# One feed-forward quantising instruction of 2048 columns becomes two of 1024, with a relu and a square between them

### What is the reference?

```python
def activation_quant(x):
    scale = 127.0 / jnp.clip(jnp.max(jnp.abs(x), axis=-1, keepdims=True), EPS, None)
    return jnp.clip(jnp.round(x * scale), -128.0, 127.0) / scale
...
gate = bit_linear(x, w_gate)
up = bit_linear(x, w_up)
activated = up * jnp.square(jax.nn.relu(gate))
activated = subln(activated, subln_weight)
return bit_linear(activated, w_down)          # quantises `activated` by row
```

### What does the change do?

The quantising in two halves.

The instruction of 2048 columns becomes two of 1024. In turns 2 to 15 the first half stands where the whole was, ahead of the relu and square of chunk 3, and the second behind them; in turn 1 both come behind them. The signal is now raised twice a tile, and GpSimd's integers wait for both.

```diff
-    s_a32, s_a8, s_dn, s_fin = (sig(n) for n in ("a32", "a8", "dn", "fin"))
+    s_a8, s_dn, s_fin = (sig(n) for n in ("a8", "dn", "fin"))
+    s_a32 = sig("a32", 2)
...
-        def quantise(t, r):
-            wait(act, s_qs, t, 1)
-            act.activation(act_w[r], act_w[r], ACT.Identity, bias=m.magic[:, 0:1], scale=qs[:]).then_inc(s_a32.sem, 1)
+        def quantise(t, r, part):
+            if part == 0:
+                wait(act, s_qs, t, 1)
+            half = act_w[r][:, part * HF:(part + 1) * HF]
+            act.activation(half, half, ACT.Identity, bias=m.magic[:, 0:1], scale=qs[:]).then_inc(s_a32.sem, 1)
...
             elif after:
-                quantise(t - 1, 1 - r)
+                quantise(t - 1, 1 - r, 0)
             relu(t, 3)
             if after and not last:
-                quantise(t - 1, 1 - r)
+                quantise(t - 1, 1 - r, 0)
+            if after:
+                quantise(t - 1, 1 - r, 1)
             square(t, 2, r)
...
         def integers(t, r, read):
-            wait(pool, s_a32, t, 1)
+            wait(pool, s_a32, t, 2)
...
-        wait(pool, s_a32, NT - 2, 1)
+        wait(pool, s_a32, NT - 2, 2)
```

### Where does the old version spend its time?

One profiled execution on the slowest core, in us unless ns is written; L12 is line 12 of the kernel. 1 busy time (PEld: TensorE's weight loads), 2 busy tenths in 40 slices (PEclk: granted clock), 3 DMA queues, 4 the chain that ended last, 5 costly groups with the idle time before them and its releaser, 6 DMA issues.

```text
span 625.3 us, 9834 instructions
## 1 busy us (share of the span) xinstructions
PE 583.8 (93%) x2618; PEld 325.7 (52%) x2618; DVE 474.0 (76%) x879; ACT 456.0 (73%) x788; POOL 375.7 (60%) x344
## 2 busy tenths in 40 slices
PE   6699999999999999979999999999779999999996
PEld 5334454536353643457777777775234444444443
DVE  3628778787777875555787879987799988888874
ACT  1273767767767666348889888988888888888892
POOL 1042626272634445546777777875788788878862
PEclk9999999999999997999999999999999999999999
DMA  8794346646465637035665665653163543643421
GB/s 298 235 265 93 79 109 194 134 168 134 168 135 168 159 131 173 26 97 176 157 194 172 178 182 154 197 157 117 44 102 76 116 112 75 127 101 75 109 59 69
DMA packets 84797, 86.23 MB, mean 138 GB/s; under 512 B 42720, under 2 KB 58592, under 8 KB 84768
## 3 DMA queue, kind: packets, MB, share of 16 engines
q1 hardware_dynamic: 84768, 85.89, 50.9%
HBM read 51.71 MB, written 4.28 MB: 90 GB/s over the span
## 4 chain that ended last, share of the span: by engine, by line
PE 28%; DVE 14%; issue 7%; ACT 5%; POOL 1%; DVEq 1%; DMA 0%; POOLq 0%
PE ps L843 23%; DVE toep L1489 3%; DVE mb L1493 3%; PE ps L1271 2%; DVE st L1416 2%; ACT kv L1334 1%; ACT kv L1336 1%; DVE x_all L1411 1%; PE ps L1316 1%; ACT big L1353 1%; PE ps L1257 1%; POOL big L1620 1%; DVE bm L1509 0%; DVE cf L1442 0%; ACT asq L1344 0%
## 5 line engine op out<-in xcount | busy, mean ns | idle before, releaser
L843 PE MATMUL ps<-kv,toep 128*128 128x288 f32 x640 | 158.6, 410 | 3.9 <-DVE big L888 2.6
L843 PEld LDWEIGHTS ps<-kv,toep 128*128 128x128 f32 x640 | 121.6, 191 | 40.3 <-issue 6.2
L1271 PE MATMUL ps<-wt,xqt 128*128 128x512 bf16 x512 | 118.4, 379 | 13.4 <-DVE toep L1489 13.4
L771 POOL TENSOR_TENSOR pts<-big 128x512 f32<-128x512 f32 x64 | 84.9, 1334 | 52.8 <-ACT big L484 52.7
L484 ACT ACTIVATE big<-ps,kscale 128x512 f32<-128x512 f32 x128 | 85.3, 687 | 37.1 <-PE ps L286 34.4
L1620 POOL TENSOR_TENSOR big<-toep,wst 128x512 f32<-128x512 f32 x64 | 83.1, 1299 | 19.4 <-DVE toep L1489 19.1
L1271 PEld LDWEIGHTS ps<-wt,xqt 128*128 128x128 bf16 x512 | 48.0, 98 | 76.0 <-DVE toep L1489 17.2
L286 PE MATMUL ps<-qx,kx 128*128 128x512 f32 x128 | 75.3, 613 | 7.0 <-DMA qx<-kv 5.2
L831 POOL TENSOR_TENSOR kv<-ctx 128x768 f32<-128x768 f32 (+1 forms) x32 | 52.8, 1649 | 30.6 <-PE ps L843 24.1
L896 DVE TENSOR_REDUCE qo<-big 128x2048 f32 (+1 forms) x30 | 67.8, 2259 | 0.0
L647 DVE RECIPROCAL yt<-ps 128x256 f32<-128x256 f32 (+1 forms) x24 | 54.8, 2285 | 16.4 <-PE ps L308 16.4
(11 more groups left out here) (136 smaller groups left out, 961.2 us busy)
## 6 DMA issues: line engine op xcount, KB each, us to landing
qx<-kv SPq DMA_DIRECT2D x128, 128.0 KB, 2.4
wst<-in_wall SPq DMA_DIRECT2D x12, 1024.0 KB, 6.7
wst<-in_wall SPq DMA_DIRECT2D x48, 256.0 KB, 3.6
toep<-krows SPq DMA_DIRECT2D x32, 256.0 KB, 3.5
ctx<-in_ctxt SPq DMA_DIRECT2D x32, 192.0 KB, 2.6
qo<-in_xt SPq DMA_DIRECT2D x8, 512.0 KB, 4.0
out_y<-ot SPq DMA_DIRECT2D x16, 256.0 KB, 2.9
conv_part<-qo SPq DMA_DIRECT2D x14, 256.0 KB, 2.8
```

The costliest lines, as they stand in the source:

```text
L771: nc.gpsimd.tensor_tensor(pts[:, n % 6, :], pt[:, 0, kv, gp * C:(gp + 1) * C], pt[:, 1, kv, gp * C:(gp + 1) * C], ALU.add).then_inc(s_ps.s ...
L843: mm = pe.matmul(m.ps[:, LB * r + lb, :].rearrange("p (b s) -> p b s", s=WIDE)[:, :, 0:PAIRS], m.toep[r][:, d * P:(d + 1) * P], m.kv[r][:, ...
L1271: mm = pe.matmul(bank[:, n % 2, :], xqt[r][:, k, :], wt[:, k, n * C:(n + 1) * C], start=(k == 0), stop=(k == CK - 1))
```

### How fast was the old version?

| | us |
|---|---|
| median of 3 runs | 627.32 (626.79 to 628.92) |
| the profiled execution's own time | 627.1 |
| its span | 625.3 |
| TensorE matmul busy | 583.8 (93%) |
| VectorE busy | 474.0 (76%) |
| ScalarE busy | 456.0 (73%) |
| GpSimd busy | 375.7 (60%) |
| the quantising, line 1353 | 15 times, 2.093 each, 11.3 of idle time before them, until VectorE's scale (line 1513) |
| GpSimd's integers, line 1628 | 14 times, 1.903 each |

### What was predicted before the run?

The prediction took a ring of dependences, no single engine, to bound the feed-forward loop. Loop losses of 2.8 to 4 us, about 1 in each of four earlier turns, 0.6 in turn 14, less 0.85, gave +7.5: 634.8 us, range 630.5 to 639.5.

### Did it help?

The edit cost 1.2% of the run time.

The changed kernel took 636.61 us (636.09 to 637.17, 4 runs) against 628.12 before (626.79 to 629.70, 4 runs): ratio 1.0125, interval 1.0106 to 1.0145. Timed once more, beside other runs of the kernel before, it took 635.48 against 629.09: ratio 1.0095, interval 1.0062 to 1.0128. It is slower by about 1%.

A forecast was written before the change was run, and what follows sets the result against it.

The forecast's parts named there:

- The path that it named, through GpSimd: GpSimd's rounding needs both halves and precedes the weighing the next maximum needs; 0.83 us of slack, overrun by 0.6.
- The split itself: ScalarE's quantising: two halves cost up to 0.37 us more than one piece; 0.25 us taken.
- GpSimd's ring: Chain from quantising through GpSimd's rounding and weighing and VectorE's maximum to the next quantising: 12.0 us per turn against 11.65.
- The step on the wait that goes: VectorE's product of chunk 3: relu starts about 0.9 us earlier, so its 0.72 us wait for ScalarE goes.
- the prediction's strongest case for a gain: GpSimd has more slack, all 13 turns gain VectorE's 0.72 us, time 618 us; faster by over 0.3% given 0.07.
- The ring's length: Feed-forward loop: GpSimd's rounding comes about 1.4 us later, making the ring 12.0 us per turn against 11.65.
- the loss in the loop's eight turns: Feed-forward loop: each of eight turns loses 0.35 to 0.5 us, 2.8 to 4 in all.
- The term that was mis-sized: The four turns ahead of the loop, with less else to do: perhaps 1 us lost each, an estimate.
- Turn 14: Turn 14 of the feed-forward: a loss of about 0.6 us.
- The last, where the weighing has no integers ahead of it: Last turn, where the weighing goes ahead of the rounding: a gain of 0.85 us.

### Why was the prediction right, and where its sum was off?

The prediction said 634.8 us, 7.5 above before; measured were 8.5 and 6.4 us in the two comparisons, and 6.20 in the part of the trace that the change touches, from the first quantising in the feed-forward to the end. The path that it named, through GpSimd, is the one that the runs show; one size of its sum and one path beside it were off.

**The main cause.** The change takes a wait of VectorE away and lengthens a ring, a chain of work that comes back to its own start one turn later, until that ring sets the turn. GpSimd runs its instructions in program order, and its integers of the tile before, which need both halves, stand ahead of its weighing of chunk 3, which the next row maximum needs. With the second half behind the relu and the square, the integers start 3.70 us after the quantising begins and no longer 2.28; 1.90 us of integers and 1.3 us of weighing follow, and the turns of the loop take 12.05 us, all but the last, against a mean of 11.65. With the integers moved behind the weighing and ScalarE left as changed, the kernel took 629.46 us against 628.97 before, and 5.04 of the 6.20 us in the feed-forward came back. That order is no gain by itself: the same move in the kernel before took 631.34 us, and its feed-forward 2.0 us more.

**The split itself.** The prediction took 0.25 us for a second instruction. Two halves in a row measured 0.28 more than one piece. But the prediction let this act in GpSimd's ring alone, and there it had one path too few: with both halves ahead of the relu, so that the split alone was left, the row maximum waited for GpSimd no longer than before (1.9 us in all), and the kernel still took 633.10 us against 628.97, 3.54 us more in the feed-forward. There the start-up goes through ScalarE's relu, and VectorE's wait for chunk 3 grows from 0.72 to 1.01 us. The 3.54 and the 5.04 overlap and are not to be added: the first is the split without the ring through GpSimd, the second is that ring taken out with the split left in. A piece of 2048 columns takes 2.09 us and one of 1024 takes 1.23, so a column costs 0.84 ns and an instruction some 0.37 us that doesn't shrink with it; of two in a row only 0.28 us of the second's shows. The Trainium skill, "ScalarE: Activation LUTs", section "Step-by-step: what each stage is for", gives 0.833 ns an element whatever the function; the trace agrees, with 0.84.

**The step on the wait that goes.** It was said that the 0.72 us in which VectorE waited for chunk 3 would go. It did: the product starts without a wait. What it is worth in the sum was not worked out ahead, and it is little. ScalarE too runs in program order, and between the scale and the relu of the next tile's chunk 0 it has the same work to do in either order, plus one start-up. In the kernel before, where the quantising began at 503.71, that relu is

```profile
507.46 0.58 ACT L1334 ACTIVATE kv<-ps 128x512 f32<-128x512 f32 x1
```

so it came 3.75 us after it; in the changed kernel it comes 4.03 us after (513.15 - 509.12). So VectorE, early at chunk 3, waits up to 0.96 us at the next chunk 0, and its products' waits for ScalarE add up to 15.0 us in the feed-forward, where they were 14.0. Even with the integers behind the weighing, most pairs of turns took 23.49 us, 0.19 more than before. This is where the gain that the early relu seems to offer went; it is also why the prediction's strongest case for a gain, 618 us by a free 0.72 us in each turn, did not come.

**The ring's length.** The integers were to come 1.4 us later and come 1.42 later (3.70 - 2.28). The ring through them was put at 12.0 us a turn and measured 12.05, and the loss in the loop's eight turns at 2.8 to 4 us. By the timelines of both kernels the eight intervals from one quantising to the next lost 0.64, 0.16, 0.64, 0.17, 0.66, 0.17, 0.64 and 0.96, in sum 4.04 us. The losses alternate since before the turns took 11.4 and 11.9, and the new ring, longer than either, takes the same 12.05 for both. The eighth is apart: it took 9.94 us before and takes 10.90.

**The term that was mis-sized.** The four turns ahead of the loop were put at 1 us each. They lost 0.64, 0.67, 0.67 and 0.28, in sum 2.26 and not 4. The first three are shorter than the loop's in either kernel, 11.15 before and 11.8 after: from the maximum to the next quantising they take 4.92 us (480.33 to 485.25 in the changed kernel) where the loop takes 5.14, so the new ring is shorter there too. The fourth took 11.76 before, as the loop's longer turns. Turn 14 was put at 0.6 and lost 0.74. The last, where the weighing has no integers ahead of it, was put at a gain of 0.85, and the stretch from the last quantising to the end took 0.89 us less. With 0.05 in turn 1 these make up the 6.20. The prediction's own terms add up to 6.55 to 7.75 us; its 7.5 takes the loop at 3.75, near the upper end. So its terms come 1.3 us too high against the part of the trace that they describe, and that the whole time came near it owes something to luck: 2.3 and 0.2 us of the two measured differences are not in the 6.20.

**What stays open.** The first comparison's interval (1.0106 to 1.0145) lies just above the 6.20 us, which are 1.0%; the second (1.0062 to 1.0128) holds it. In the six profiled runs the stages ahead of the feed-forward's first quantising vary by 5.3 us. TensorE, busy for 422 of the 447.5 us of that stretch in the kernel before, was granted 0.99 of full speed there in the three runs that were early and 0.98 in the three that were late. Early were the kernel before and the two other kernels with the split; late were the changed kernel, twice, and the kernel before with the integers moved. The last tile's clock cost one run 1.7 us more. That is enough for the difference, but no run shows that it is all of it, nor why the clock differed. Both halves ahead of the relu together with the integers behind the weighing was not run, so what the earlier relu alone is worth is not separated.

### What carries over to other kernels?

On an engine that works in order, moving half an instruction behind another one lets one consumer start early and holds the other back by the whole of what stands between; price both, and follow the later one through its next engine's order before counting the wait that goes. Here the wait that was removed came back at the next place where the same engine was needed, since the engine's work in the ring had not got less. Splitting an instruction adds its start-up to each ring that passes through it: here 0.28 us a turn, more than the earlier start gave.

### What was not expected?

In the kernel before, putting GpSimd's integers behind a weighing that had 0.8 us of slack made it 0.3% slower (631.34 against 628.97, ratio 1.0032, interval 1.0010 to 1.0054). In its profiled run the feed-forward took 2.0 us more. The transposing of the integers went out later, the transposing of the next tile's rows behind it in SyncE's program followed later, and TensorE waited for those rows up to 2.01 us, which it never did in the kernel before; in one turn, 0.80 us longer, the scale waited instead for a root that GpSimd computes behind the integers. Whether that is all of the 0.3% is open: its three executions with a mean granted clock of 0.992 took 628.68, 628.88 and 629.71 us, and the eleven of the kernel before at 0.991 to 0.994 took 627.26 to 630.48.

TensorE's granted clock was 0.50 of full speed (1.2 GHz of 2.4) from 622.5 to 625.5 us, in the last tile of one run of the changed kernel, where another had 1.00 throughout that work; the same twelve matmuls took 4.44 us and not 2.75 (eleven of them recorded there). Shortly ahead of it TensorE had waited 1.51 us for integers of GpSimd's, in both runs alike, so that wait does not tell them apart.
